# Expert token lists built on chip by one-hot matmuls instead of scattered to DRAM

### What does this kernel compute?

```python
x = x + tanh(g_xattn[0]) * xattn(layernorm(x), ctx_512, Wq, Wkv_expand, Wout)
# ffn(xf):
scores = softmax(xf @ gate_w.T)
weights, idx = top_k(scores, 2)
h = einsum('td,eid->eti', xf, w1)
g = silu(h) * einsum('td,eid->eti', xf, w3)
eo = einsum('eti,edi->etd', g, w2)
y = einsum('etd,te->td', eo, comb(weights, idx))
z = silu(xf @ ws1.T) * (xf @ ws3.T) @ ws2.T
x = x + tanh(g_ffn[0]) * ffn(layernorm(x))
```

### What was edited?

The lists stay in on-chip memory. For each batch VectorE compares each token's place (row in a block of 128, and block) with a row of numbers, which gives two one-hot matrices for each group of 128 tokens and choice; the row one-hots are multiplied by the token number and by the two halves of the weight (by GpSimd in the loop, by VectorE and ScalarE in the last batch), and eight matmuls place them into a bank that VectorE adds to `got`. One more set of three matmuls picks the blocks of the 39 tiles. Scatters, list stores and list loads are gone. In the last batch VectorE's split of weight piece 10 moves behind the last `base`, and before the first expert steps TensorE waits for the weights of the expert concerned instead of for all. The core of the diff:

```diff
...
+        rows = sb("rows", [P, 2 * RING * D])
+        Y = rows[:, 0:RING * D].rearrange("p (s d) -> p s d", s=RING)
...
+        send = rows[:, 0:3 * PER * P].bitcast(F16).rearrange("p (v g r) -> p v g r", v=3, g=2 * PER)
+        in_row = rows[:, 3 * PER * P:4 * PER * P].bitcast(F16).rearrange("p (g r) -> p g r", g=2 * PER)
+        in_block = rows[:, 4 * PER * P:5 * PER * P].bitcast(F16).rearrange("p (g r) -> p g r", g=2 * PER)
+        got = sb("got", [P, 3, P], F16)
...
-            load_pieces(12, 15)
-            store_base(B - 1, 0, 1)
-            load_pieces(15, PIECES)
-            store_base(B - 1, 1, PER)
-
-
-            sp.wait_ge(table_ready, 1)
-            sp.wait_ge(st_init, 48)
-            sp.wait_ge(st_pairs, 16 * 2 * NT)
-
...
-            for j in range(AHEAD):
-                load_list(j)
+            load_pieces(12, PIECES)
+            store_base(B - 1)
+
...
+            def send_lists(b):
+
+                pool.wait_ge(st_init, 32)
+                pool.wait_ge(row_hot, b + 1)
+                pass_waits(pool)
+                for v in range(3):
+                    nc.gpsimd.tensor_tensor(send[:, v], in_row, by_row(sent[:, v]), ALU.mult).then_inc(hots, 1)
...
-                elif nxt:
-                    scatter_pairs(prev)
                 else:
-                    scatter_pairs(prev, (0,))
-                    split_piece(4)
+                    send_lists(prev)
...
-            scatter_pairs(B - 1)
             split_piece(11)
 
 
             def gather(j):
-                pool.wait_ge(ld_list[j % AHEAD], 16 * (j // AHEAD + 1))
-                pass_waits(pool)
                 nc.gpsimd.indirect_dma_start(
                     out=G[:, j % RING, :], out_offset=None, in_=xrows[:, :],
-                    in_offset=bass.IndirectOffsetOnAxis(ap=entry[:, j, 0:1], axis=0)).then_inc(ld_rows[j % RING], 16)
+                    in_offset=bass.IndirectOffsetOnAxis(ap=entry[:, j:j + 1], axis=0)).then_inc(ld_rows[j % RING], 16)
 
             pool.wait_ge(st_rows, 16 * NT)
+            pool.wait_ge(entry_ready, 1)
+            pass_waits(pool)
             for j in range(RING):
                 gather(j)
             pool.wait_ge(eT_mm, 1)
+            pass_waits(pool)
             gather(RING)
...
+            def send_lists(f):
+
+                act.wait_ge(row_hot, f + 1)
+                for v, i in [(1, g) for g in range(2 * PER)] + [(2, g) for g in range(PER, 2 * PER)]:
+                    last = nc.scalar.activation(send[:, v, i, :], in_row[:, i, :], ACT.Copy,
+                                                scale=sent[:, v, i // PER, i % PER:i % PER + 1])
+                last.then_inc(hots, 1)
...
-            split_piece(15)
             rows_hi(0, 0)
             rows_hi(1, 1)
+            split_piece(15)
             tanh_e(0, 0)
+            act.wait_ge(weight_ready, 1)
...
+                step(V.tensor_scalar(sent[:, 0], sent[:, 0], float(SQ), None, ALU.add))
+                high = step(V.tensor_scalar(high16[:, :, :], m[:, 3:5, :], S_SEND, None, ALU.mult))
...
+                step(V.tensor_copy(sent[:, 1], high16[:, :, :]))
+                step(V.scalar_tensor_tensor(out=sent[:, 2], in0=m[:, 3:5, :], scalar=S_SEND, in1=high16[:, :, :],
+                                            op0=ALU.mult, op1=ALU.subtract))
+                wait_step(last)
+                step(V.tensor_scalar(spot_i[:, 0], slot[:, :, :], 7, None, ALU.arith_shift_right))
+                last = step(V.tensor_scalar(spot_i[:, 1], slot[:, :, :], P - 1, None, ALU.bitwise_and))
                 assert n[0] == ROUTE2
-                V.tensor_copy(count[:, 0, :], seen[:, :]).then_inc(pairs_ready, 1)
+                wait_step(last)
+                V.tensor_copy(spot[:, :, :, :], spot_i[:, :, :, :]).then_inc(spots_ready, 1)
+
+            def add_lists(b):
+
+                dve.wait_ge(lists_mm, b + 1)
+                V.tensor_tensor(got[:, :, :], score_bank[1][:, 0:3 * P].rearrange("p (v r) -> p v r", v=3), got[:, :, :],
+                                ALU.add).then_inc(lists_added, 1)
+
+            def by_row(v):
+                return v.unsqueeze(2).to_broadcast([P, v.shape[1], P])
+
+            def by_group(v):
+                return v.unsqueeze(1).to_broadcast([P, 2 * PER, P])
+
+            def groups(v):
+                return v.rearrange("p k i -> p (k i)")
+
+            def one_hots(b):
+
+                dve.wait_ge(spots_ready, b + 1)
+                V.tensor_tensor(in_row, by_group(along[:, :]), by_row(groups(spot[:, 1])), ALU.is_equal).then_inc(row_hot, 1)
+                V.tensor_tensor(in_block, by_group(along[:, :]), by_row(groups(spot[:, 0])), ALU.is_equal).then_inc(hots, 1)
+
+            def send_lists(b):
+
+                dve.wait_ge(row_hot, b + 1)
+                V.tensor_tensor(send[:, 0], in_row, by_row(groups(sent[:, 0])), ALU.mult).then_inc(hots, 1)
+                V.tensor_tensor(send[:, 2, 0:PER], in_row[:, 0:PER], by_row(sent[:, 2, 0]), ALU.mult).then_inc(hots, 1)
...
+            def pick_tiles():
+
+                at = [2]
+                dve.wait_ge(pos_out, B)
+                link(V.tensor_tensor(tiles_e[:, 0, :], seen[:, :], list_at[:, :], ALU.subtract), at)
+                link(V.tensor_scalar(tiles_i[:, 0, :], tiles_e[:, 0, :], float(P - 1), None, ALU.add), at)
+                link(V.tensor_scalar(tiles_i[:, 1, :], tiles_i[:, 0, :], 7, None, ALU.arith_shift_right), at)
+                link(V.tensor_copy(tiles_e[:, 1, :], tiles_i[:, 1, :]), at)
+                link(V.tensor_tensor(tiles_e[:, 2, :], tiles_e[:, 1, :], before_e[:, :], ALU.mult), at)
+                link(V.tensor_reduce(starts[:, 0:1], tiles_e[:, 2, :], AX.X, ALU.add), at)
+                link(V.tensor_tensor(starts[:, 1:2], starts[:, 0:1], own_e[:, 1:2], ALU.add), at)
+                V.tensor_scalar(pick[:, :], tile_no[:, :], starts[:, 1:2], None, ALU.is_equal).then_inc(pick_ready, 1)
...
+                return at
...
+            def read_entries():
+
+                def column(v):
+                    return score_bank[0][:, v * TILES:(v + 1) * TILES]
+
+                dve.wait_ge(entry_mm, 1)
+                V.scalar_tensor_tensor(out=found[:, :], in0=column(0), scalar=0.0, in1=spare_at[:, 1, :],
+                                       op0=ALU.is_ge, op1=ALU.mult).then_inc(entry_step, 1)
+                dve.wait_ge(entry_step, 1)
+                V.scalar_tensor_tensor(out=entry[:, :], in0=column(0), scalar=float(TOK), in1=found[:, :],
+                                       op0=ALU.add, op1=ALU.add).then_inc(entry_ready, 1)
+                V.tensor_copy(spare_at[:, 0, :], column(2)).then_inc(entry_step, 1)
+                dve.wait_ge(entry_step, 2)
+                V.scalar_tensor_tensor(out=found[:, :], in0=column(1), scalar=1.0, in1=spare_at[:, 0, :],
+                                       op0=ALU.mult, op1=ALU.add).then_inc(entry_step, 1)
+                dve.wait_ge(entry_step, 3)
+                V.tensor_scalar(weight[:, :], found[:, :], gl[:, 1:2], 1.0 / S_SEND, ALU.mult,
+                                ALU.mult).then_inc(weight_ready, 1)
...
                 router_place(f)
+                one_hots(f)
+                send_lists(f)
                 turn_lo(c, "g", 0)
                 hidden(f, 1)
-                split_piece(10)
+                at = pick_tiles()
                 hidden(f, 2)
                 turn_lo(c, "g", 1)
-                tile_table()
+                add_lists(f)
                 base(f, 0)
+                hidden(f, 3)
+                read_entries()
+                tile_table(at)
                 turn_lo(c, "g", 2)
-                hidden(f, 3)
                 base(f, 1)
                 turn_lo(c, "g", 3)
                 base(f, 2)
+                base(f, 3)
+                split_piece(10)
                 split_piece(12)
                 split_piece(13)
-                base(f, 3)
...
                             router_place(prev)
+                            one_hots(prev)
...
-                    if not nxt and g == 2:
-                        router_choose(prev, 1)
                     dve.wait_ge(a_hi, 4 * b + g + 1)
                     lo(aTv[:, 1, g, :], mm_bank[g][:, :], aTv[:, 0, g, :], S_A / (S_P * S_KV)).then_inc(a_lo, 1)
+                if prev is not None:
+                    add_lists(prev)
                 if not nxt:
-                    router_place(prev)
                     split_piece(3)
...
             split_piece(14)
-            split_piece(15)
             rows_lo(0, 0)
             rows_lo(1, 1)
+            split_piece(15)
             hidden_e(0, 0)
...
+            def place_lists(b):
+
+                pe.wait_ge(hots, HOTS * (b + 1))
+                for g in range(2 * PER):
+                    last = nc.tensor.matmul(score_bank[1][:, 0:3 * P].rearrange("p (v r) -> p v r", v=3),
+                                            in_block[:, g, :], send[:, :, g, :], start=g == 0, stop=g == 2 * PER - 1)
```

(127 more changed lines are left out.)

82 lines of the change are left out of this document (26 added, 56 removed).

### Where does the old version spend its time?

One profiled execution on the slowest core, in us unless ns is written; L12 is line 12 of the kernel. 1 busy time (PEld: TensorE's weight loads), 2 busy tenths in 40 slices (PEclk: granted clock), 3 DMA queues, 4 the chain that ended last, 5 costly groups with the idle time before them and its releaser, 6 DMA issues. The chain is left out here.

```text
span 519.7 us, 8145 instructions
## 1 busy us (share of the span) xinstructions
PE 436.1 (84%) x2432; PEld 232.6 (45%) x2433; DVE 318.6 (61%) x641; ACT 245.8 (47%) x425; POOL 245.0 (47%) x209
## 2 busy tenths in 40 slices
PE   2699599988999889987867625999999999999991
PEld 1355355554555545553333202455455545445540
DVE  4798868987588865897988761433433334343330
ACT  4878644663356534485746320343344343434430
POOL 4008325405544154465687813255555555455432
PEclk9999989999999999998978855999999999999997
DMA  8970001120011100325747664266576575655653
GB/s 327 412 304 1 0 1 42 42 81 2 1 64 38 61 0 0 108 116 182 244 121 241 165 122 102 41 109 113 104 121 109 99 119 102 123 105 110 108 75 42
DMA packets 26375, 55.31 MB, mean 106 GB/s; under 512 B 9136, under 2 KB 9264, under 8 KB 25712
## 3 DMA queue, kind: packets, MB, share of 16 engines
q0 software_dynamic: 9760, 20.49, 22.3%
q1 hardware_dynamic: 16592, 34.54, 20.2%
HBM read 31.51 MB, written 23.50 MB: 106 GB/s over the span
## 5 line engine op out<-in xcount | busy, mean ns | idle before, releaser
L1293 PE MATMUL bank<-arena 128*128 128x512 f16 (+1 forms) x576 | 109.5, 347 | 3.2 <-issue 1.5
L1293 PE MATMUL bank<-arena,GT 128*128 x468 | 109.6, 385 | 0.1
L526 POOL DMA_INDIRECT out<-Y,entry x39 | 61.6, 1579 | 84.4 <-ACT Y L792 39.0
L1293 PE MATMUL bank<-arena,gT 128*128 (+1 forms) x330 | 84.1, 393 | 6.3 <-DVE gT L815 5.8
L1293 PEld LDWEIGHTS bank<-arena 128*128 128x128 f16 x576 | 55.9, 98 | 51.4 <-issue 3.8
L541 ACT ACTIVATE arena<-bank 128x512 f16<-128x512 f32 (+1 forms) x88 | 49.7, 586 | 52.5 <-PE bank L1293 32.3
L1293 PEld LDWEIGHTS bank<-arena,GT 128*128 128x128 f16 x468 | 46.3, 99 | 48.5 <-issue 3.1
L815 DVE TENSOR_TENSOR GT<-bank,GT 128x512 f16<-128x512 f32 x39 | 27.0, 692 | 61.0 <-ACT GT L541 61.0
L453 POOL TENSOR_TENSOR arena<-arena,rd 128x1024 f32<-128x1024 f32 x16 | 30.5, 1905 | 52.3 <-DVE rd L928 52.3
L1293 PEld LDWEIGHTS bank<-arena,gT 128*128 128x128 f16 x330 | 32.7, 100 | 44.7 <-DVE gT L815 5.8
L1293 PE MATMUL bank<-arena,x2T 128*128 128x512 f16 x192 | 47.9, 403 | 4.4 <-DVE x2T L815 4.4
(11 more groups left out here) (126 smaller groups left out, 596.2 us busy)
## 6 DMA issues: line engine op xcount, KB each, us to landing
x_sb<-in_experts SPq DMA_DIRECT2D x16, 768.0 KB, 6.1
xrows<-xn SPq DMA_DIRECT2D x16, 256.0 KB, 2.2
out<-x_sb SPq DMA_DIRECT2D x16, 256.0 KB, 2.1
xrows<-Y SPq DMA_DIRECT2D x1, 2304.0 KB, 23.9
out<-Y SPq DMA_DIRECT2D x1, 2304.0 KB, 28.8
x_sb<-in_x SPq DMA_DIRECT2D x2, 1024.0 KB, 7.8
x_sb<-in_x SPq DMA_DIRECT2D x1, 2048.0 KB, 15.8
arena<-in_wq SPq DMA_DIRECT2D x1, 1024.0 KB, 8.0
```

The lines of the kernel that those rows point to most:

```text
L526: nc.gpsimd.indirect_dma_start(out=out, out_offset=bass.IndirectOffsetOnAxis(ap=entry[:, j, 0:1], axis=0), in_=Y[:, j % RING, :], in_offse ...
L1293: last = nc.tensor.matmul(dst, a, b, start=n == 0, stop=n == len(steps) - 1)
```

### How fast was the old version?

| what | before |
|---|---|
| median of 3 runs | 522.28 us |
| the profiled execution, its span | 521.47 us, 519.7 us |
| TensorE busy | 436.1 us (84%) |
| VectorE, ScalarE, GpSimd busy | 318.6, 245.8, 245.0 us |
| TensorE waiting for gathered rows (G<-xrows) before its transposes | 14.8 us |
| scatters to the lists, 32 | 34.1 us on GpSimd |

### Faster or slower?

The edit cost 3.8% of the run time.

The kernel after takes 543.96 us (median of 4 runs, 543.31 to 544.82), beside 523.32 us (4 runs) for the kernel before: a ratio of 1.0385, 95% interval 1.0333 to 1.0438. The profiled execution after took 544.82 us, its span is 542.9 us; before it was 519.7 us.

A forecast was written before the change was run, and what follows sets the result against it. TensorE was taken as 80 to 90% busy in the loop and binding the experts; +6 us in the loop and about 1 us before the experts made +7 at most, partly absorbed by waits: +6, so 528 us, range 513 to 539.

The forecast's parts named there:

- The direction: Whole kernel: slower by over 1% was given the largest chance, 0.45, against 0.28 within 1% and 0.27 faster by over 1%.
- I charge 2 us for each of the three batches in the loop: +6 us: Loop: VectorE's one-hots and TensorE's eight matmuls per batch, with TensorE 80 to 90% busy, cost 2 us each, +6 us.
- an estimate of about 4: Loop, VectorE: two one-hot passes of 1.21 us and some short operations add about 4 us a batch.
- Scatters gone, list round trip gone: GpSimd's scatters (10.9 us a batch), their round trip through DRAM and the list loads disappear.
- "Nothing gained, about 1 us lost" before the experts: Between attention and experts: the first expert product starts at 320 to 322 instead of 319.90, about 1 us lost.
- The prediction's chain: Before the experts: late piece 10 split, piece 14's load, ScalarE 1.48 us, VectorE split 1.75 us, then the first rows.
- the 308 us given: Last batch: VectorE splits piece 10 only after the last base, at about 308 us instead of 286.36.
- 7 to 9: Before the experts: piece 14's load starts near 310 and takes 7 to 9 us, giving 318.
- The experts stay bound by TensorE: Expert loop: it stays bound by TensorE.
- The other side: Bases done by 302, piece 14 landed by 309, first product near 312, loop norms shorter: 514 us; 0.27 faster by over 1%.

### Why was the prediction wrong?

The prediction was 528 us (513 to 539): 2 us for each of three batches in the loop, about 1 us lost between attention and experts. The time was 543.96 us, above the range. The direction was right. (The lists of three batches are made in the loop: two in its passes, one beside the attention of the last batch, here the last loop batch. Lengths of stretches are read from the profiled executions, between starts of TensorE's work.)

- **Main cause of the outcome.** The one-hot work was put into the in-order programs of VectorE, GpSimd and TensorE ahead of work that TensorE's chain needs. The loop lost 4.8, 4.9 and 10.9 us, 20.6 of the 23.2 us by which the profiled spans differ. Moving the one-hots of the loop behind the third pair of transposes and the last loop batch's list matmuls behind the output products cut these to 2.65, 2.56 and 2.53 us, measured together with two further moves behind the loop (the last one-hots behind a g transpose, piece 10 split early); all four moves gave 525.06 us, level with before (1.0007, 0.9977 to 1.0038). So 12.9 of the 20.6 us came off by order, 1.5 of them list matmuls of the third batch that then stand behind its stretch. Of the 7.7 us that stay, 2.9 are the list matmuls of the other two batches; the stretches behind the loop are 4.0 us shorter than before and make up for part of it.
- **The step that failed: "I charge 2 us for each of the three batches in the loop: +6 us".** The new work was sized rightly. VectorE's passes over 1,024 elements took 1.22 us each, its busy time rose by 3.2 us in a pass (49.16 to 52.35), beside an estimate of about 4; the eight matmuls took 1.46 us, beside 1.4. Wrong was to take the 2 us from TensorE's busy share, without asking what stands behind the new work on VectorE and who waits for it. In each pass VectorE's 2.4 us of one-hots came ahead of a low half on which the third pair of probability transposes depends; that wait grew from 1.72 to 4.39 us, and the product behind it took 3.59 us instead of 2.75, with the granted clock of the pass at 0.97 instead of 1.00. The three batches cost 4.8, 4.9 and 10.9 us, not 2 each. With the one-hots alone moved behind that pair, the kernel took 534.53 us and its passes 64.8 and 64.7 us instead of 67.4 and 67.5. With all four moves a pass costs 2.6 us, near the 2 us charged: the charge fits an order that the kernel did not have.
- **What it did not see: the last loop batch.** It charged the same 2 us there. But GpSimd splits a weight piece ahead of the products that fill the lists, TensorE's list matmuls wait 7.08 us for them, and the attention's output products stand behind. About 3.2 us of the 10.9 came earlier. The trace points to the router's choice, moved ahead of a low half for which TensorE then waited 3.08 us; that is argued, as no run moved it back. With the list matmuls alone moved behind the output products the kernel took 536.03 us, and this stretch 57.94 us instead of 66.15.
- **Scatters gone, list round trip gone: right, and without effect on the time.** The wait of 14.08 us for the first gathered rows vanished; the first rows were transposed without a wait at the end of the feed-forward.
- **"Nothing gained, about 1 us lost" before the experts: right in size, in part by luck.** From the attention's output products to the first expert product it was 68.56 us before and 69.69 after. The prediction's chain (the late split of weight piece 10, then the load of piece 14 into its buffer) is what the trace shows. Two of its terms missed in opposite ways: the last base came later than the 308 us given, 58.4 us after the output products instead of 56.7, and the load took 4.31 us from the end of the split, not 7 to 9. It also had nothing for the list work of the last batch itself, which cost TensorE a wait of 5.51 us ahead of this. With piece 10 split early the wait before the experts fell from 10.05 to 5.68 us, that stretch by 4.7 us and the time to 538.13 us; what is left of the wait is VectorE splitting three other pieces (5.09 us).
- **The experts stay bound by TensorE: right.** 199.80 us before, 198.48 us after, of which TensorE was busy 182.2 us both times.
- **The other side (GpSimd's freed time shortens the norms): only in the last loop batch, and small.** The first transposes of normed rows came 11.1 us after the output products began instead of 13.3; in a pass they came 14.6 us after its first scores before and after.

The Trainium skill, page "Perfetto Trace Analysis", section "Optimization Strategy", says to find the gaps of the engine in question, which dependency blocks it there, and how to make that start sooner. The runs agree: each move goes to one gap of TensorE and what ended it, and the four together took 18.9 us off.

### What carries over to other kernels?

Moving work from a DMA queue to engines that run in order is costed by place as well as by amount: for each engine, ask what stands behind the new instructions in its program and who waits for that. Here the same instructions cost the loop 20.6 us in one order and 7.7 us in another. And when a long wait is removed, look for the second one that ends nearly as late: here a weight piece's split, moved back to make room, kept the first expert product where it was.

### What did the runs show of the hardware?

- VectorE and GpSimd were slower side by side than alone. In the kernel with the lists on chip, a one-hot pass of 128 x 1,024 elements on VectorE took 1.22 us in the loop's first pass, where GpSimd stood still. In the last loop batch GpSimd began to split a weight piece at 261.69: the pass that it met for its last 0.5 us took 1.23 us, the next one, beside it all along, 1.94 us:

```profile
260.99 1.23 DVE L1048 TENSOR_TENSOR rows<-along,spot 128x1024 f16<-128x1024 f32 x1
262.13 1.94 DVE L1049 TENSOR_TENSOR rows<-along,spot 128x1024 f16<-128x1024 f32 x1
```

  That split took 4.89 us; the one before it, from 251.62 us on, took 3.52 us. With all four moves another piece's split, beside VectorE's one-hots and products of the last batch, took 6.82 us. GpSimd's three list products took 5.59 us while VectorE stood still, and 8.63 us beside VectorE in the kernel with only the list matmuls moved behind the output products. The Trainium skill, "GPSIMD Engine Reference", section "1. Specifications", lists GpSimd's access to SBUF as shared with VectorE, in contention with VectorE's instructions in a 2-port mode or with two SBUF inputs; the numbers agree.
- A long wait was followed by a lower clock. In the kernel with the lists on chip, the eight list matmuls of a batch took 1.46 us where the granted clock was full (2.4 GHz), and 2.74 us after the wait of 7.08 us, where it was half (1.2 GHz). The wait's length alone does not decide it: a wait of 2.04 us ahead of the third pair of transposes was followed by a product of 2.75 us with the one-hots moved alone, and of 4.29 us with all four moves. Each line below gives start:end, length, busy time and instructions of TensorE's matmuls, its weight loads, VectorE, ScalarE and GpSimd, then the granted clock as a fraction of full, DMA share and GB/s:

```profile
272.20:275.00 2.80, 2.80 (x9) 1.33 (x10) 0.03 (x1) 2.68 (x2) 2.80 (x4) 0.50 0.00 0
139.80:141.30 1.50, 1.50 (x11) 0.94 (x10) 0.90 (x2) 0.60 (x1) 0.00 (x0) 1.00 0.00 0
```
